# Attention kernel with routed experts: one exponential per unit, row maxima and row sums on VectorE, and the joins of the probabilities in front of the exponentials

### What does this kernel compute?

```python
def _gqa_swa_attention(q, k, v, slide):          # 32 query heads, 8 key heads, HD = 128, slide = 64
    qg = q.reshape(B, Hkv, G, N, D)
    s = einsum('bhgnd,bhmd->bhgnm', qg, k) * scale
    mask = (j <= i) & (i - j < slide)
    s = where(mask, s, -inf)
    p = softmax(s, axis=-1)
    return einsum('bhgnm,bhmd->bhgnd', p, v)

xn = _layernorm(x)
x = x + attention(xn, wq, wk, wv) @ wo.T + mean_of_top2(relu(xn @ W_e + b_e))
```

### What was edited?

In the loop of the first seven passes, the join of unit s-2 stands in front of the exponentials of unit s on ScalarE, where it stood behind them, behind the items and behind the casts of weights. The four exponentials with a bias (the negated maximum) and a running sum become one exponential of 128x384 with neither. VectorE gets a subtraction of the maxima behind the reduction, and a reduction for the sums in front of the reciprocal; each has a semaphore of its own. The negated maxima go to four columns of PSUM. The last pass keeps its four exponentials.

```diff
+        negated = p_scores[:, 2, 0, 4:8]
@@ ScalarE, a_step
                 if joining and s == 1:
                     rows_joined(g, 0, last)
                     rows_hi(g, 0)
+                if 2 <= s <= T + 1:
+                    p_joined(g, s - 2)
                 if s == 1:
@@
                     act.wait_ge(s_max, unit(g, s + 1))
-                    for c in range(4):
-                        e = nc.scalar.activation(pr[:, s % 2, c, :], pr[:, s % 2, c, :], ACT.Exp,
-                                                 bias=nmax[:, s % 2, c:c + 1], scale=1.0,
-                                                 accum_out=rsum[:, s % 2, c:c + 1])
-                    e.then_inc(p_exp, 1)
+                    nc.scalar.activation(pr[:, s % 2, :, :], pr[:, s % 2, :, :], ACT.Exp).then_inc(p_exp, 1)
@@
-                if 2 <= s <= T + 1:
-                    p_joined(g, s - 2)
                 if tile_at(JOIN_STEP, s, last) is not None:
@@ VectorE, a_pass
                         dve.wait_ge(s_read, unit(g, s + 1))
-                        nc.vector.tensor_reduce(nmax[:, s % 2, :], scores, AX.X, ALU.max, negate=True).then_inc(s_max, 1)
+                        nc.vector.tensor_reduce(negated, scores, AX.X, ALU.max, negate=True).then_inc(s_top, 1)
+                        dve.wait_ge(s_top, g * T + s + 1)
+                        nc.vector.tensor_tensor(scores, scores, over(negated, 4, KW), ALU.add).then_inc(s_max, 1)
@@
                         dve.wait_ge(p_exp, unit(g, s + 1))
+                        nc.vector.tensor_reduce(rsum[:, s % 2, :], pr[:, s % 2, :, :], AX.X, ALU.add).then_inc(s_sum, 1)
+                        dve.wait_ge(s_sum, g * T + s + 1)
                         nc.vector.reciprocal(rinv, rsum[:, s % 2, :]).then_inc(p_inv, 1)
```

More of the change, by code:

```diff
@@ L240, in build @@
         item_mm, item_out = sem("item_mm"), sem("item_out")
-        s_mm, s_read, s_max = sem("s_mm"), sem("s_read"), sem("s_max")
+        s_mm, s_read, s_max, s_top, s_sum = sem("s_mm"), sem("s_read"), sem("s_max"), sem("s_top"), sem("s_sum")
         p_exp, p_inv, p_norm = sem("p_exp"), sem("p_inv"), sem("p_norm")
```

### What did one profiled run look like?

The page is one execution under the profiler, slowest core; times in us unless marked ns, Lnnn a source line. Parts: engine busy times, 40 slices in busy tenths (PEclk is TensorE's granted clock), DMA queues, the critical chain, the costliest instruction groups (busy, mean ns, idle before and its releaser), DMA issues.

```text
span 704.4 us, 10104 instructions
## 1 busy us (share of the span) xinstructions
PE 651.5 (92%) x3164; PEld 542.3 (77%) x3164; DVE 317.9 (45%) x662; ACT 438.1 (62%) x1030; POOL 299.4 (43%) x279
## 2 busy tenths in 40 slices
PE   8999988999899988999899987999899997999997
PEld 8888866788677876788677876788677875788886
DVE  6532146514554245533554255533555155432453
ACT  4552588655784478645785378656784468745753
POOL 3253165315562077313653067412744065511535
PEclk9999999999999999999999999999999999999999
DMA  8564668346954468525964468535964469534425
GB/s 300 194 244 148 186 162 200 89 87 187 222 135 80 161 159 200 103 58 176 232 155 77 141 162 212 108 57 177 217 158 87 119 182 216 102 75 163 104 69 186
DMA packets 129860, 107.24 MB, mean 152 GB/s; under 512 B 88240, under 2 KB 103600, under 8 KB 129840
## 3 DMA queue, kind: packets, MB, share of 16 engines
q1 hardware_dynamic: 124064, 92.58, 48.8%
q0 software_dynamic: 5776, 14.42, 10.2%
HBM read 69.23 MB, written 17.04 MB: 122 GB/s over the span
## 4 chain that ended last, share of the span: by engine, by line
PE 64%; ACT 23%; DVE 7%; issue 5%; POOL 1%; DMA 0%; ACTq 0%; DVEq 0%
PE p_item L1186 25%; PE p_out L1324 9%; PE p_o L1341 6%; PE p_y L1186 6%; PE p_item L1231 6%; ACT ring L777 5%; PE p_out L1330 4%; PE p_scores L1370 4%; ACT pT L755 3%; ACT w_e_hi L640 3%; ACT pT L757 3%; ACT w_q_hi L640 2%; DVE nmax L1087 1%; DVE oT_lo L1063 1%; ACT xgT_hi L747 1%
## 5 line engine op out<-in xcount | busy, mean ns | idle before, releaser
L506 POOL TENSOR_TENSOR w_e_lo<-stage,w_e_hi 128x1024 fp32r<-128x1024 f32 x46 | 112.4, 2537 | 165.9 <-ACT w_e_hi L640 165.9
L777 ACT ACTIVATE ring<-ring,nmax 128x96 f32<-128x96 f32 x224 | 81.3, 364 | 70.0 <-DVE nmax L1087 69.8
L1341 PE MATMUL p_o<-pT,v 128*128 128x256 f32 x256 | 70.3, 398 | 45.3 <-ACT pT L757 45.3
L1186 PE MATMUL p_item<-xT_hi,w_q_hi 128*128 128x512 f32 x256 | 106.7, 417 | 0.0
L1324 PE MATMUL p_out<-w_o_hi,oT_hi 128*128 128x512 f32 x252 | 101.3, 402 | 0.8 <-ACT oT_hi L805 0.7
L1186 PE MATMUL p_item<-xT_hi,w_q_lo 128*128 128x512 f32 x256 | 100.4, 392 | 0.0
L1186 PE MATMUL p_item<-xT_lo,w_q_hi 128*128 128x512 f32 x256 | 99.7, 390 | 0.0
L1324 PE MATMUL p_out<-w_o_lo,oT_hi 128*128 128x512 f32 x252 | 99.6, 395 | 0.0
L1341 PEld LDWEIGHTS p_o<-pT,v 128*128 128x128 f32 x256 | 46.8, 191 | 63.5 <-ACT pT L757 37.9
L1046 DVE TENSOR_TENSOR acc<-p_out,acc 128x512 f32<-128x512 f32 x63 | 43.2, 686 | 95.4 <-PE p_out L1330 95.4
L512 POOL TENSOR_TENSOR carry<-iota_e 128x1 f32<-128x1 f32 x69 | 17.5, 253 | 151.2 <-ACT y L802 96.7
(11 more groups left out here) (192 smaller groups left out, 1287.2 us busy)
## 6 DMA issues: line engine op xcount, KB each, us to landing
stage<-in_we SPq DMA_DIRECT2D x46, 512.0 KB, 4.9
stage<-in_wq SPq DMA_DIRECT2D x16, 512.0 KB, 4.9
stage<-in_wo SPq DMA_DIRECT2D x16, 512.0 KB, 7.5
be_b<-in_be SPq DMA_DIRECT2D x23, 256.0 KB, 3.4
v_rows<-qT SPq DMA_DIRECT2D x16, 256.0 KB, 2.1
v<-v_rows SPq DMA_DIRECT2D x16, 256.0 KB, 3.3
y_rows<-y POOLq DMA_DIRECT2D x3, 768.0 KB, 6.2
acc<-in_x SPq DMA_DIRECT2D x8, 256.0 KB, 8.4
```

The lines of the kernel that those rows point to most:

```text
L506: nc.gpsimd.tensor_tensor(lo_ap, staged(name), F(hi_ap), ALU.subtract).then_inc(w_split, 1)
L777: e = nc.scalar.activation(pr[:, s % 2, c, :], pr[:, s % 2, c, :], ACT.Exp, bias=nmax[:, s % 2, c:c + 1], scale=1.0, accum_out=rsum[:, s % ...
L1186: ins = nc.tensor.matmul(out_ap, a, b, start=(n == 1), stop=(n == 3 * len(terms)))
L1341: ins = nc.tensor.matmul(p_o[:, jj * 256:(jj + 1) * 256], v[:, b, t, jj, :], pT[:, jj, :, :], start=True, stop=True)
```

### What were the times without the change?

| what | value |
|---|---|
| time, median of 3 | 707.69 us |
| the profiled execution: its own time, its span | 706.1 us, 704.4 us |
| granted TensorE clock, mean over the span | 0.988 |
| TensorE (PE) busy | 651.5 us, 92% |
| ScalarE (ACT) busy | 438.1 us, 62% |
| VectorE (DVE) busy | 317.9 us, 45% |
| GpSimd (POOL) busy | 299.4 us, 43% |
| chain that ended last, by engine | PE 64%, ACT 23%, DVE 7%, issue 5% |

### Did it help?

The edit saved 4.8% of the run time.

The kernel after takes 673.89 us (median of 4 runs, 673.56 to 674.21) against 707.59 us before (median of 4, 707.16 to 708.71): a ratio of 0.9521, 95% interval 0.9505 to 0.9538. The span of the profiled execution went from 704.4 to 671.2 us, 33.2 us less; the granted clock over the span is 0.997. TensorE is busy 96% of it, VectorE 56%, ScalarE 57%.

A forecast was written before the change was run, and what follows sets the result against it. The prediction took TensorE to bound the kernel; 3.8 us saved per pass, 27 us in seven, made 28 us with some slow matmuls gone, so 679.5 us, 8 times in 10 between 667 and 692.

The forecast's parts named there:

- TensorE bounds the kernel and its wait for the join lies on the path: Nearly all TensorE idles in the loop is its wait for the join: 45.3 us, 28 waits, four in each of seven passes.
- The exponentials shrink from about 1.65 us to 0.5 us per unit on ScalarE: Per unit, ScalarE loses four exponentials of 364 ns with sum reads, about 1.65 us, and gains one of 128x384, estimated 0.5 us.
- VectorE pays 62 us for it and can hold them: VectorE gets two operations of about 0.55 us each per unit, 62 us over 56 units, which its 45% share holds.
- In step 2 the wait goes: The 2.20 us wait goes, but `oT_hi` comes only some 1.1 us earlier, and TensorE's output projection waits for it.
- In step 3 the join now delays the exponential: `xgT_lo` ends 7.6 us after `oT_hi` where it ended after 7.25; the expert's product in step 4 waits for it.
- 0.8 us for steps 2 and 3, 1.5 for step 4, 1.5 for step 6: Gains per pass: about 0.8 us, then 1.50 us wait gone in step 4, a like one in step 6; 3.8 us.
- 1 us for slow matmuls after the long wait: Some slow matmuls after TensorE's long wait also go, taking the sum from 27 us in seven passes to 28 us.
- VectorE setting the pace in all 56 units: Rival: two VectorE operations, 1.1 us per unit, set the loop's pace, some 724 us; chance of slower by over 0.2%: 0.035.

### Why was the prediction right, and which of its terms were too small?

The forecast was 679.5 us with a range of 667 to 692; the kernel takes 673.9 us, down from 707.6. The main cause of the gain is the place of the join, ScalarE's two copies that put the transposed probabilities together. TensorE's wait for them fell from 45.3 to 1.8 us. With the join moved alone, the four exponentials kept, the kernel took 681.5 us, 3.5% less than before; with the single exponential and the join at its old place, 695.3 us, 1.6% less. The whole change gives 4.8%.

**TensorE bounds the kernel and its wait for the join lies on the path: right.** The span shrank by 33.2 us, all of it in the seven passes that have joins: 7 passes at 80.2 us before and 75.6 us after make 32, and slow matmuls that went (told below) the last 1.

**The exponentials shrink from about 1.65 us to 0.5 us per unit on ScalarE: right.** The one of 128x384 takes 523 ns, against four of 364 ns with reads of the sums. Casts on the same engine took 624 ns for 512 columns (`w_k_hi`) and 1049 ns for 1024 (`w_e_hi`), 0.83 ns per column. By this estimate 96 columns are 0.08 us of the 364 ns, and the rest is a cost per instruction; how much of it the bias and the sum make, no run sets apart. The Trainium skill, "VectorE: DVE Perf Modes", section "The TRN2 errata", says that instructions of VectorE and ScalarE with operands in SBUF pay a fixed extra cost, once for a large tile and again for each small one; 364 ns for 96 columns and 523 ns for 384 agree with that in kind.

**VectorE pays 62 us for it and can hold them: right.** Its busy time grew by 60 us, from 317.9 to 378.3, and its two new operations, the subtraction of the maxima and the reduction for the sums, took 554 and 553 ns. A further reduction in front of each exponential (25 us more of VectorE) left the kernel at 674.6 us, so there VectorE has room. Behind the exponential it has none in step 3: a second reduction of the sums made a pass longer by 0.5 us at the full clock, about what one reduction takes, where one in every unit would be 4.4 us (8 times 0.55).

**In step 2 the wait goes, but `oT_hi`, behind the item's copy, the expert's rows and the relu, comes only 1.1 us earlier and becomes a wait: right, and a little small.** It came 1.4 us earlier (its cast starts 10.38 us after the step's scores before, 8.97 after), and TensorE's output projection waits for it 11.5 us in seven passes.

**In step 3 the join now delays the exponential, so that `xgT_lo` ends 7.6 us after the start of `oT_hi` instead of 7.25, and the expert's product waits for it: right.** It ends 7.4 us after, where it ended 7.1 us after in a pass at the full clock before, and the product waits 9.2 us in seven passes. These two waits are why step 3 gave only 0.35 us and step 4 0.09 us, though waits of 1.75 and 1.52 us for the join went.

**0.8 us for steps 2 and 3, 1.5 for step 4, 1.5 for step 6, so 3.8 us per pass: this is the term that was mis-sized.** A pass got 4.6 us shorter. From the scores of step 2 to the expert's product in step 4 it gave 1.17 us (17.60 us before, 16.43 after) where 0.8 was counted: `oT_hi` came 1.4 us earlier and not 1.1, and the way from there to the product grew by 0.25 us and not 0.35. What is left of step 4 gave 1.74 us where 1.5 was counted, and step 6 gave 1.70. Here the step that failed is that a wait was priced at the idle time which the trace shows in front of the matmul: that was 1.52 us in step 4 and 1.44 in step 6. In a steady stream the matmuls of 512 columns are shown as 0.39 us long though the next starts 0.23 us later, so idle time begins in the record some 0.16 us after the engine could have gone on; and the four matmuls of a unit took 1.13 us after a wait and 1.02 without one. Together that makes 0.27 us per wait, near the 0.22 and 0.26 us that steps 4 and 6 show. That this is the whole of the difference was worked out, not tested by itself.

The Trainium skill, "Trainium Kernel Development and Optimization", section "Performance Expectations", calls the busy time of matmuls a bad metric for how close a kernel is to roofline, because they are pipelined; this trace agrees that they overlap, with those 0.39 us for a start every 0.23 us.

**1 us for slow matmuls after the long wait: right in size.** Before, in the later six passes, four had a stretch at half the clock. They were 0.02 to 0.8 us longer than the 80.17 us of the passes without one, 1.1 us in all, since TensorE then waited less for the join of step 3 (0.78 us instead of 1.75). The kernel after has such a stretch in the first pass alone.

**VectorE setting the pace in all 56 units, 724 us, as the strongest way to the other side:** two runs of the kernel after rule it out, one with the reduction of the maxima made twice and one with that of the sums made twice. They took 674.6 and 683.8 us, where it would have given some 706.

With the join moved, the single exponential saves more than the time by which it shortens the way to `xgT_lo`. With the four exponentials kept, a pass at the full clock took 76.0 us and not 75.6, which is 3 us in seven; yet the kernel took 681.5 us and not 677. There TensorE's wait for `xgT_lo` was 1.87 us and not 1.44, and two of the later passes, in which the clock fell behind it, took 1.6 us more each.

### What carries over to other kernels?

For each wait of the bounding engine, look where the instruction it waits for stands in its own engine's order: work whose input has long been there should not stand behind work whose input comes late (moving two copies gave 3.5%, taking 56 us of work off the same engine 1.6%). Before counting the wait as won, follow the order on to the next operand that the bounding engine needs, as part of it may come back there. Work added to an engine with room is free only where its result is not next in line: one more reduction cost nothing that shows in front of the exponential and 10 us behind it.

### What did the runs show of the hardware?

A small delay can cost several times its length by way of TensorE's clock. With a second reduction of the row sums added to the kernel after, TensorE's wait in front of the expert's product grew from 1.44 to 1.90 us. Passes in which the granted clock stayed at 1.00 (2.4 GHz) became 0.5 us longer; in four of the six later passes it fell to 0.50 (1.2 GHz) behind that wait, matmuls of 512 columns then started every 0.43 us and not every 0.23, and the pass was 1.6 us longer still. The kernel after, with 1.44 us, has no such stretch in its later six passes. The same 1.90 us gave a stretch in four passes and none in two; why is not shown.

The Trainium skill, "TensorE: Matmul & The Clock Gate", section "Why this matters for your kernels", advises to keep gaps between bursts of matmuls short, since an idle engine goes back to its lower clock; the traces agree in kind, though the clock fell here after a gap of no more than 1.9 us.

What such a stretch costs depends on what follows. In the kernel before it cost 0.02 to 0.8 us of a pass, because the next wait, for a join that ScalarE set, took it up; behind the wait for `xgT_lo`, in the kernel with the second sum and in the one with the join alone moved, nothing took it up and it cost 1.6 us. In one pass of the latter the stretch lay in front of that wait, which then was 0.85 us instead of 1.87, and the pass was only 0.3 us longer.
